# Cross-attention and butterfly FFN: one context load, one selector copy and one row copy moved

**Profile.** The page is one execution under the profiler, slowest core; times in us unless marked ns, Lnnn a source line. Parts: engine busy times, 40 slices in busy tenths (PEclk is TensorE's granted clock), DMA queues, the critical chain, the costliest instruction groups (busy, mean ns, idle before and its releaser), DMA issues.

```text
span 190.1 us, 4792 instructions
## 1 busy us (share of the span) xinstructions
PE 180.7 (95%) x1854; PEld 138.2 (73%) x1854; DVE 136.8 (72%) x311; ACT 121.2 (64%) x243; POOL 129.6 (68%) x106
## 2 busy tenths in 40 slices
PE   7899998998999999999999999998898999999994
PEld 2475776576687687686687786875686987899994
DVE  7687687774886896897897887989779896551110
ACT  0455747758658858768759759799593699960000
POOL 0233999799999999999999999999402730065000
DMA  6999999989459669364262362000000000001011
GB/s 171 293 323 235 308 192 242 166 221 304 106 129 257 147 183 304 82 160 120 71 168 77 86 167 56 3 3 2 5 0 0 3 0 0 0 0 59 28 55 55
DMA packets 17632, 22.72 MB, mean 120 GB/s; under 512 B 4194, under 2 KB 15588, under 8 KB 17316
## 3 DMA queue, kind: packets, MB, share of 16 engines
q1 hardware_dynamic: 16224, 20.41, 41.6%
q10 hardware_dynamic: 1380, 1.97, 3.5%
HBM read 8.87 MB, written 0.92 MB: 51 GB/s over the span
## 4 chain that ended last, share of the span: by engine, by line
PE 64%; DVE 15%; DMA 7%; POOL 4%; ACT 3%; issue 2%; ACTq 2%; DVEq 0%; POOLq 0%
PE psum L672 10%; PE psum L656 8%; PE psum L358 8%; PE psum L347 8%; PE psum L335 7%; PE psum L377 7%; PE psum L393 7%; DMA wq_sb<-in_wq 4%; DVE negmax L959 3%; PE psum L411 3%; DMA kst<-k_part 3%; DVE wup L1116 2%; PE psum L518 2%; DVE x1T L1278 2%; ACT qst L748 1%
## 5 line engine op out<-in xcount | busy, mean ns | idle before, releaser
L959 DVE TENSOR_REDUCE negmax<-psum 112x2 f32<-112x750 f32 x64 | 57.7, 931 | 12.0 <-PE psum L358 10.3
L804 ACT ACTIVATE probs<-psum 128x448 f32<-128x448 f32 (+1 forms) x90 | 45.3, 545 | 10.9 <-PE psum L377 10.0
L377 PEld LDWEIGHTS psum<-qst,kst 112*128 112x128 bf16 x384 | 22.8, 97 | 12.9 <-ACT probs L804 4.6
L358 PE MATMUL psum<-kst,qst 96*112 96x375 bf16 x128 | 30.8, 324 | 1.0 <-DMA kst<-k_part 0.6
L377 PE MATMUL psum<-qst,kst 112*128 112x112 bf16 x384 | 30.3, 213 | 0.9 <-ACT probs L804 0.6
L393 PE MATMUL psum<-probs,v_sb 128*17 128x113 f32 (+1 forms) x768 | 25.6, 262 | 0.4 <-ACT probs L806 0.2
L335 PE MATMUL psum<-ctx_sb,wk_sb 96*128 96x375 f32 (+1 forms) x64 | 24.2, 486 | 0.5 <-DMA ctx_sb<-in_ctx 0.4
L347 PE MATMUL psum<-wv_sb,ctx_sb 96*128 96x256 f32 (+3 forms) x96 | 23.3, 380 | 0.1
L656 PE MATMUL psum<-x1T,wup 128*128 128x384 f32 (+1 forms) x96 | 21.3, 373 | 0.5 <-DVE x1T L1278 0.5
L347 PEld LDWEIGHTS psum<-wv_sb,ctx_sb 96*128 96x128 f32 (+3 forms) x96 | 17.5, 187 | 2.8 <-DVE k_rest L939 0.5
L656 PEld LDWEIGHTS psum<-x1T,wup 128*128 128x128 f32 x96 | 17.1, 188 | 3.3 <-DVE x1T L1278 0.7
(11 more groups left out here) (129 smaller groups left out, 330.3 us busy)
## 6 DMA issues: line engine op xcount, KB each, us to landing
kst<-k_part SPq DMA_DIRECT2D x24, 192.0 KB, 3.3
kst<-k_part SPq DMA_DIRECT2D x36, 96.0 KB, 2.5
ctx_sb<-in_ctx SPq DMA_DIRECT2D x8, 281.2 KB, 5.9
qst<-q_all SPq DMA_DIRECT2D x12, 168.0 KB, 3.6
kst<-probs SPq DMA_DIRECT2D x6, 192.0 KB, 5.0
wexp_sb<-in_wexp SPq DMA_DIRECT2D x1, 1028.0 KB, 6.4
wcon_sb<-in_wcon SPq DMA_DIRECT2D x1, 1024.0 KB, 5.5
table<-in_fu ACTq DMA_DIRECT2D x1, 1016.0 KB, 9.7
```

The lines of the kernel that those rows point to most:

```text
L358: last = mm(psum[0:NQ, MAXB[p % 2] + m, 0:NKV], queries(b)[0:SROW, h, :], kst[0:SROW, b % 3, h, 0:NKV], start=True, stop=True)
L377: last = mm(block_of_scores(b, s)[:, j, :], kst[0:KROWS, b % 3, h, P * c:P * c + P], queries(b)[0:KROWS, h, :], start=True, stop=True)
L804: af(probs[0:m, s % 6, :, 0:NQ], block_of_scores(b, s)[0:m], ACT.Exp).then_inc(S["exp_done"], 1)
L959: dve.tensor_reduce(negmax[:, 2 * p:2 * p + 2, 0], psum[0:NQ, bank:bank + 2, 0:NKV], AX.X, ALU.max, negate=True).then_inc(S["s_done"], 1)
```

**Timings so far.**

| | us |
|---|---|
| median of 3 runs | 192.09 (191.58 to 192.48) |
| the profiled execution's own time | 192.12 |
| its span in the profile | 190.1 |
| PE busy | 180.7 (95%) |
| VectorE (DVE) busy | 136.8 (72%) |
| GpSimd (POOL) busy | 129.6 (68%) |
| ScalarE (ACT) busy | 121.2 (64%) |

**Task.**

```python
q = (layernorm(x) @ Wq + bq)          # 8 x 112 x 256 -> 16 heads of 16
k = (ctx @ Wk + bk); v = (ctx @ Wv + bv)   # 8 x 375 x 192
attn = softmax(clip(q k^T * D**-0.5, -10000, 10000))
attn = 1/Nkv everywhere if any attn is nan
x = x + (attn v) @ Wo + bo
h = layernorm(x) @ W_exp + b_exp
h = butterfly(h, up_weights)
h = gelu(h + up_bias)
h = butterfly(h, down_weights)
x = x + h @ W_con + b_con + down_bias
```

**Modification.** Three pieces are moved.

1. The load of context 3 is issued behind that of context 2, ahead of the third query stack. It stood behind the selector copies.
2. The selector rows of slot 2 are copied behind the K stack of batch 2 rather than ahead of it; the two copies get a semaphore each, and step b waits for its own.
3. The second half of the row of maxima of batch 7 is copied by VectorE in its last step, behind the branch on the largest maximum and ahead of `upper_up(0)`. It was copied by ScalarE behind the exponentials 10 and 11 of batch 6.

```diff
@@ sync
             stack_k(1, 2)
             load_ctx(2)
+            sp.wait_ge(S["v_ready"], 2)
+            load_ctx(3)
             sp.wait_ge(S["ql_done"], 4)
             for part in range(3):
                 stack_q(sp, 2, part)
             sp.wait_ge(S["sel_done"], 2)
-            for slot in (1, 2):
-                sp.dma_start(kst[SROW:KROWS, slot, :, :], kst[SROW:KROWS, 0, :, :]).then_inc(S["sel_in"], 16)
+            sp.dma_start(kst[SROW:KROWS, 1, :, :], kst[SROW:KROWS, 0, :, :]).then_inc(S["sel_in1"], 16)
 
             for b in range(NB - 2):
-                if b + 3 < NB:
+                if 0 < b and b + 3 < NB:
                     sp.wait_ge(S["v_ready"], 2 * b + 2)
                     load_ctx(b + 3)
...
                 stack_k(b + 2, 2)
                 if b == 0:
+                    sp.dma_start(kst[SROW:KROWS, 2, :, :], kst[SROW:KROWS, 0, :, :]).then_inc(S["sel_in2"], 16)
                     sp.dma_start(wcon_sb[:, :, :], wcon).then_inc(S["wcon_in"], 16)
@@ tensor, last_step
                 times_v(b, 0)
-                pe.wait_ge(S["row_done"], 2 * b + 2)
+                pe.wait_ge(S["last_row"], 1)
                 scores_t(b, 6)
@@ tensor, step
                 if b in (1, 2):
-                    pe.wait_ge(S["sel_in"], 32)
+                    pe.wait_ge(S[f"sel_in{b}"], 16)
@@ scalar, step
                 take_exp(b, 10, 11)
-                if b == NB - 2:
-                    row_of_maxima(b + 1, 1)
@@ vector
             def keep_maxima(b):
-                dve.wait_ge(S["row_done"], 2 * b + 2)
+                dve.wait_ge(S["row_done"], 2 * b + 2 if b < NB - 1 else 2 * b + 1)
...
                     if not more:
+                        dve.wait_ge(S["row_done"], 2 * b + 1)
+                        dve.tensor_copy(queries(b)[SROW:KROWS, 8:H, :],
+                                        maxima_t(b, SROW, H).unsqueeze(1).to_broadcast([H, 8, NQ])).then_inc(S["last_row"], 1)
                         upper_up(0)
                         upper_up(1)
```

More of the change, by code:

```diff
@@ L154, in program @@
             x_in0 x_in1 ctx_in0 ctx_in1 ctx_in2 wq_in bq_in wk_in wv_in ident_in identb_in up_in wexp_in cu_in down_in wcon_in misc_in
-            warm dve_set sel_done sel_in ln_stats ln_rstd ln_done xt_ready xt_done xt_turned q_ready qh_done qr_done qm_done ql_done
+            warm dve_set sel_done sel_in1 sel_in2 ln_stats ln_rstd ln_done xt_ready xt_done xt_turned q_ready qh_done qr_done qm_done ql_done
             q_in0 q_in1 q_in2 q_in3 mean_col kst_in0 kst_in1 kst_in2
@@ L158, in program @@
             k_ready kh_done k_done km_done kl_done v_ready v_done
-            s_ready s_done max_step nm_done nt_ready nt_free row_done dve_step flag_set
+            s_ready s_done max_step nm_done nt_ready nt_free row_done last_row dve_step flag_set
             st_ready exp_done bounded clip_step p_free o_taken o_step sums_taken
```

**Estimate beforehand.** TensorE, waiting for a K piece, was taken to bound the join of batches 0 and 1, and VectorE's chain alone the end. With 1.0 us added and 0.5 removed, it forecast 192.5 us, range 191.8 to 193.3.

**Effect.** Slower: a run takes 0.62% more time than it did.

| | before | after |
|---|---|---|
| median of 20 runs, us | 192.50 (191.48 to 194.41) | 193.84 (191.83 to 196.15) |
| ratio | | 1.0062 (95% interval 1.0043 to 1.0080) |
| span of the profiled execution, us | 190.1 | 191.8 |
| mean granted clock of that span | 1.000 | 0.990 |

The change makes the kernel 0.6% slower, some 1.2 us; 192.5 us had been forecast. The ratios in this text leave out executions over 1.5% above the fastest of the same kernel, so a ratio need not be the quotient of the two medians beside it.

A forecast was written before the change was run, and what follows sets the result against it.

The forecast's parts named there:

- Step 1: Join of batches 0 and 1: batch 2's last K piece lands sooner, so TensorE loses its idle time; 0.5 us removed.
- Step 2: End of the last batches: the copy ahead of VectorE's first weight cut lengthens VectorE's chain; 1.0 us added.
- Step 3: End of the last batches: without its copy, ScalarE's exponentials and TensorE's last products end up to 0.9 us sooner, gaining nothing.

**Why the prediction was wrong.**

The prediction took 0.5 us off for a K piece of batch 2 that lands sooner, put 1.0 us on for a copy on VectorE's chain, and came to 0.5 us slower, 192.5 us with a range up to 193.3. (0.5 of 192.1 us is 0.3%, where the sum says 0.2%; nothing hangs on it.) Measured were 193.84 us and a ratio of 1.0062, out of the range. The step that failed is one that the sum put at nothing: that ScalarE's relief lets TensorE arrive sooner at its wait for VectorE. That sooner arrival was the cost.

**The main cause is the granted clock of TensorE behind an idle stretch that the change lengthens.** In the profiled execution of the changed kernel TensorE stands idle 2.15 us (0.13 us before) until VectorE's flag for nan. Then the granted clock is 0.75 and 0.63 in the next two stretches, and sixteen fp32 matmuls take 5.41 us instead of 3.72. These 1.69 us are the difference of the two spans. Of the twenty executions of the changed kernel, 17 had a mean clock of 0.982 to 0.991; of 34 of the kernel before that ran beside the experiments, two had. The three changed ones with full clock took 191.83, 192.30 and 192.70 us; their median is no more than the 192.50 us of the kernel before. With only the copy moved to VectorE, the four executions at full clock took 191.56 to 191.87 us and the six at a lower one 193.41 to 194.87 us, beside 192.00 us before. With the idle time filled by matmuls that nobody reads, ten of ten executions had the full clock, and the ratio to the kernel before was 1.0011 (0.9989 to 1.0034). With half of the weight matmuls ahead of the flag it was 0.9890 (0.9825 to 0.9954) in four executions, again with no fall of the clock. In the kernel before, an added reduction on VectorE made an idle time of 2.0 us, and a granted clock of 0.50 followed it in the profiled execution; the only other execution kept the full clock.

A granted clock of 0.50 is the lower of the two levels, 1.2 GHz. The Trainium skill, TensorE: Matmul & The Clock Gate, section "What's actually happening", says that the gate sets this clock by how busy the engine has been recently. By that rule, the trace agrees: the fall comes behind 2.20 us in which PE was busy for 0.11 us.

**Step 1, the K piece: the moved transfers do not take its wait away, and a lead gained there was lost at the flag.** The prediction had the last K piece of batch 2 land sooner, so that TensorE starts the second step, the one of batch 1, 0.5 us sooner and keeps it. The changed kernel's trace shows TensorE 0.89 us sooner there, with no wait. But in four other traces with the same moves the wait is there, at 0.44, 0.77, 0.85 and 0.89 us. Of three with the transfers in the order of before, two have it (0.58 and 0.86 us), and the one with the added reduction has none. The wait varies from execution to execution, whichever order is used. And where the step did start 0.89 us sooner, the lead was lost at the flag: the weight matmuls started at 135.61 against 135.57 us. The context itself did land sooner, in 3.7 us rather than 7.2, but TensorE waited for it in neither kernel.

**Step 2, the copy: the 1.0 us were 0.63 us, and moved the flag by nothing.** The prediction put a copy of 1.0 us on VectorE's chain to the flag. The estimate from a reduction of 750 elements in 0.93 us was too high for a bf16 copy of 896. The larger mistake was to read a row of instructions without gaps on VectorE as VectorE's own pace. It shares that stretch with GpSimd. These are GpSimd's first cut of a weight and VectorE's last step to the flag, before and after:

```profile
130.04 2.69 POOL L1469 TENSOR_TENSOR wup<-whole,wup 128x512 fp32r<-128x512 f32 x2
...
135.19 0.21 DVE L1220 TENSOR_TENSOR isnan<-ltot 128x1 f32<-128x1 f32 x1
```

```profile
130.10 2.69 POOL L1472 TENSOR_TENSOR wup<-whole,wup 128x512 fp32r<-128x512 f32 x2
...
135.05 0.39 DVE L1223 TENSOR_TENSOR isnan<-ltot 128x1 f32<-128x1 f32 x1
```

The flag ends 5.36 us behind GpSimd's start before (135.40 less 130.04) and 5.34 us after (135.44 less 130.10). With only the copy moved it is 5.34 us, and 5.34 us with the idle time filled. These 5.34 us are the length of GpSimd's four weight cuts: in all four profiles VectorE's last step ends within 0.03 us of the last cut. That step, on 128x1, lasted 0.21 to 0.40 us in these four, and 0.16 us in three other profiles where the cuts had ended ahead of it. GpSimd's start in turn lies 95.2 to 95.3 us behind the start of its folding (34.86 and 34.84 us) in both kernels. So VectorE, 0.95 us sooner at 127.28 or 126.33 us, lost its lead again: the copy took 0.63 us, and the two weight casts behind it 1.87 us rather than 1.54.

The distance is not always the same. With only the transfers moved it is 5.54 us in both profiles: there the flag waited for ScalarE's last exponential, whose copy had stayed ahead of it. With half of the weight matmuls ahead of the flag it is 5.68 us. There VectorE began 1.60 us later than in the changed kernel's profile, at 127.93 us, and GpSimd stood idle 0.36 us for one of its casts; again the last step ended with GpSimd's last cut:

```profile
130.17 2.69 POOL L1473 TENSOR_TENSOR wup<-whole,wup 128x512 fp32r<-128x512 f32 x2
133.22 2.62 POOL L1473 TENSOR_TENSOR wup<-whole,wup 128x512 fp32r<-128x512 f32 x2 [0.36 <-DVE wup L1117]
...
135.45 0.40 DVE L1224 TENSOR_TENSOR isnan<-ltot 128x1 f32<-128x1 f32 x1
```

So the copy is free only while VectorE stays ahead of GpSimd. The Trainium skill, SBUF — State Buffer, section "SBUF: two separate sides", says that the port pair shared by VectorE and GpSimd is an exclusive lock. By that rule, the trace agrees: in the kernel before these casts of equal size took from 674 to 1495 ns beside GpSimd's instructions, and the last step to the flag ended with GpSimd's last cut. No run here separated the two engines, so the lock as the cause is argued and not shown; the distances are measured.

**Step 3, the step that failed.** The prediction saw that ScalarE's relief lets TensorE's last products end up to 0.9 us sooner, ahead of the flag, and left it there because they are not the last to arrive. It took the added wait as free. It was the costly thing: an earlier arrival at a flag that GpSimd's cuts hold back is more idle time, and the low clock behind it cost 1.69 us. With only the copy moved the profiled wait was 1.23 us (in an execution with the full clock), and six of ten executions had the low clock. The sooner second step, where it happened, made it 2.15 us.

**What stays open.** The moved transfers alone gave 1.0098 (1.0057 to 1.0138) in one sample and 1.0018 (0.9979 to 1.0057) in another, with the clock low in 4 of 6 and 3 of 10 executions, one of these at 0.757 and 226.34 us. Their profiled executions had the full clock and an idle time at the flag as short as before, 0.09 and 0.08 us, so where it falls there was not seen, and that the moved transfers lower the clock in some other way is not ruled out. Against it stands that the two kernels with the same moved transfers and the wait covered by matmuls had no low clock in 14 executions. Nor do the runs say what decides whether 1.2 or 2.0 us of idle time are followed by a fall in a given execution: the fall was seen at the flag in the two profiled executions with a wait of 2.15 and 2.00 us, and the one with 1.23 us had none.

**What to carry to other kernels.**

Ahead of a wait, ask who sets the time of the flag: if shortening TensorE's work only makes it arrive sooner, the gain turns to idle time, and the matmuls behind it may run at half the clock. Move independent matmuls into such a wait; here that turned 0.6% slower into 1.1% faster than the kernel before (four executions, interval 0.5% to 1.8%). An engine without gaps need not be its own limit: look whether its last step ends together with an instruction of another engine, in more than one profile.

**What the hardware showed beyond that.**

- A bf16 copy of 16 x 896 from PSUM to SBUF took 0.63 us on VectorE and 0.91 us on ScalarE.
- The wait for one and the same K piece varied by as much in either order of issue: 0 to 0.89 us in the five profiles with the moved transfers, 0 to 0.86 us in the three without.
